# A graph layer on one core: five row slots for the pair fetches, look-ups between query products, message groups of the sums over two steps, weights read back flat

## The chip, the cores and the metric

The kernel runs on one core of a Trainium2 chip. TensorE (PE) multiplies matrices, VectorE (DVE) and ScalarE (ACT) work element by element, GpSimd (POOL) also issues the indirect DMAs, and SyncE (SP) issues plain ones. The metric is the device time of one execution in microseconds (us), the median of some runs.

## The reference, cut to what matters

50,000 nodes of 128 features, 25,000 edges sorted by `dst`, 4 heads:

```python
key   = (x[dst] @ Wk + bk)                     # per edge
msg   = (x[src] @ Wm + bm)
query = (x[src] @ Wq + bq) / sqrt(DH)
scores = sum(query * key, per head)
e = exp(scores - segment_max(scores, src)[src])
alpha = e / segment_sum(e, src)[src] * count(src)[src]
out = segment_sum(msg * alpha, dst)            # one row per node
h = relu(batchnorm(out @ W1 + b1))             # mean and variance over all nodes
y = layernorm(x + h @ W2 + b2)
```

A source node that has one edge gets alpha = 1 whatever its score. So scores are computed only for edges whose source occurs more than once.

## The kernel before

The 25,000 edges are 196 tiles of 128, in 28 groups of 7 tiles (`GROUPS`, `U`, `GW` = 896 edges). The kernel goes through these stages:

- **Lists.** DVE sorts the sources and finds 42 tiles of pairs (`PT`), edges that share a source. Beside it POOL fetches the rows x[src] of message groups 0 to 14 (`EARLY`) with one indirect DMA for each tile (line 583), PE turns them (`flip`, 1719) and multiplies by Wm (`wide`, 1714 and 1715), ACT copies between (728, 733).
- **Pairs.** 18 blocks (`BLOCKS`) of 7 tiles: 6 of queries (`is_query`), then 12 of keys, two for each query block. POOL fetches a block into row slot `k % 2` of `rows` and waits before block k until block k - 2 has been turned by PE (`p_turned`). PE turns it, ACT copies it to `ringA` (768), PE multiplies. For key blocks DVE multiplies query and key (1510), and PE sums by head (`score_heads`, 1861). The key rows are x[dst], and dst is known only through a look-up: for each of 42 units (two tile columns) PE spreads positions (`tell`, 1840), DVE makes a one-hot (1471), PE multiplies it with the dst table (`find`, 1851), and DVE picks the value (`choose`, 1479). All seven units of a query block stand ahead of that block's wait for its rows and its `flip`.
- **Softmax.** A chain of DVE scans and small PE turns over 42 x 128 pairs, with messages 15 to 19 between. POOL fetches those rows and the first 4 tiles of `REST` (`MID_SOFTMAX`). `REST` is the 56 tiles of message groups 20 to 27.
- **Weights to their edges.** The weights of pair columns 0 to 23 (`SENT`) go out as 48 indirect DMAs of POOL to `alpha_d` (660). The other 36 tile columns (`placed`) are laid into PSUM by PE from one-hots that DVE makes (1524, 1526, 1921). SP then waits for all sends and reads `alpha_d` back in four DMAs straight into `whole`, whose rows have 28 values and 4 of padding (474). DVE adds the laid ones (`add_laid`, 1533). DVE splits the first quarter into three bf16 parts, POOL the other three (393 to 399).
- **Sums.** For each group g PE expands the weights over features (`expand`, 1931), DVE multiplies (`weigh`, 1550) and does a running sum (`scan`, 1565), and PE multiplies by W1 (`first_layer`). In groups 0 to 5 (`BLANK`) DVE masks the product (`keep`, 1571). From group 6 on POOL masks the sums first (681) and follows this with one or two fetches of `REST`, until none is left. `EXTRA` names the steps in which a late message group is turned and multiplied too: `extra_turn` after the step's product, then at the next step `extra_wide` ahead of `first_layer`, which waits for the finished message (`m_kept`). Both use the PSUM half that the next `first_layer` writes. ACT squares and moves the products (787, 792, 794) and makes the extra copies (742, 746).
- **Batch norm, edges, dense turns.** From there on DVE adds, takes statistics and scales 28 chunks of nodes (1676, 1651, 1689), while POOL scatters the edge rows (705).

Each engine's work stands in program order, and semaphores join the engines. A waiting instruction holds all behind it on its engine.

Of the kernel before, what the change touches and what calls it, by code (L numbers as in the profile page):

```python
# [17 lines left out]
H = 4  # L18
DH = D // H
EPS = 1e-5  # L20
P = 128
TILES = -(-E // P)
U = 7
# [16 lines left out]
BLOCKS = 3 * PG  # L40
UNITS = PT
EARLY = 15
PLACE = 13
SHADE = 20
EXTRA = {3: 20, 6: 21, 9: 22, 12: 23, 15: 24, 18: 25, 21: 26, 24: 27}
BLANK = 6
REST = [(g, k) for g in range(SHADE, TILES // U) for k in range(U)]
MID_SOFTMAX, BEHIND_WEIGHTS, AHEAD_OF_ENDS = 4, 10, 28
QUERIES = 20
LOOK = 26  # L50
SENT = 24
WIDE = SORT + P
ROOM = 8224
LOW = -1.0e30
# [52 lines left out]
def build(nc, x, src, dst, Wk, bk, Wm, bm, Wq, bq, W1, b1, gamma, beta, W2, b2, y):  # L107
    ctx = ExitStack()
    with ctx:
# [3 lines left out]
        def sem(name):  # L113
            return ctx.enter_context(nc.semaphore(name))
# [169 lines left out]
        dst_split, unit_told, hot_made, unit_found, chosen = (  # L284
            sem(n) for n in ("dst_split", "unit_told", "hot_made", "unit_found", "chosen"))
        counts_made = sem("counts_made")
        p_in = [sem(f"p_in{h}") for h in range(2)]
        p_turned, px_kept, p_made, q_kept, qk_made, s_made, s_kept = (
            sem(n) for n in ("p_turned", "px_kept", "p_made", "q_kept", "qk_made", "s_made", "s_kept"))
        gen_ready, gen_in, gen_pe, gen_act, gen_dve, gen_done, gen_out = (  # L290
# [69 lines left out]
        def group(t, g):  # L360
            return t[:, g * GW:(g + 1) * GW]

        free_slots = [2 + (EARLY + i) % 3 for i in range(3)] + [0, 1]

        def slot_of(g):
            return 2 + g % 3 if g < EARLY else free_slots[(g - EARLY) % 5]
# [11 lines left out]
        def is_query(k):  # L378
            return k < PG
# [42 lines left out]
        def _(sp):  # L422
# [47 lines left out]
                sp.dma_start(nodes(z_d, c), zring[:, 0:2, :].rearrange("p a n -> p (a n)")).then_inc(zeroed, 16)  # L470

            sp.wait_ge(a_out, 16 * 2 * SENT)
            for n in range(4):
                sp.dma_start(whole[:, n * U:(n + 1) * U, 0:U * H],
                             alpha_d.rearrange("(p g t) h -> p g (t h)", p=P, t=U)[:, n * U:(n + 1) * U, :])\
                  .then_inc(a_in[n], 16)
            sp.wait_ge(at_split, 1)
            sp.wait_ge(rest_split, 3)
# [50 lines left out]
        def _(pool):  # L529
# [51 lines left out]
            def fetch(slot, table, t, done, first=0, past=U):  # L581
                for k in range(first, past):
                    pool.indirect_dma_start(out=rows[:, slot, k * D:(k + 1) * D], out_offset=None, in_=x[:, :],  # L583
                                            in_offset=column(table, t + k)).then_inc(done, 16)

            def fetch_messages(g):
                last = slot_before(g)
                if last is not None:
                    pool.wait_ge(m_turned, last + 1)
                if g >= EARLY and slot_of(g) < 2:  # L590
                    pool.wait_ge(p_turned, BLOCKS)
                fetch(slot_of(g), src_i, g * U, m_in[slot_of(g)])

            pool.wait_ge(indexed, 1)
# [21 lines left out]
            step.n, step.local = before  # L616
            with pool.Else():
                for k in range(BLOCKS):
                    if k >= 2:
                        pool.wait_ge(p_turned, k - 1)  # L620
                    n = k - PG
                    if is_query(k):
                        fetch(k % 2, pair_i[:, 0, :], k * U, p_in[k % 2])
                    else:
                        pool.wait_ge(keys_set, n + 1)
                        fetch(k % 2, pair_i[:, 1 + n % 2, :], (n // 2) * U, p_in[k % 2])
                step.skip(SORT)

            for g in range(EARLY, SHADE):
# [87 lines left out]
        def _(act):  # L717
# [64 lines left out]
            def square(g):  # L782
                if g >= 2:
                    act.wait_ge(squares, g - 1)
                if g < BLANK:
                    act.wait_ge(h_kept, g + 1)
                    act.activation(zring[:, 2 + g % 2, :], group(big, g), ACT.Square,
                                   accum_out=sums[:, 1, g:g + 1]).then_inc(squares, 1)
                    return
                h = PS[2 * (g % 2) + 1][:, 0:GW]  # L790
                act.wait_ge(h_made, g + 1)
                act.activation(zring[:, 2 + g % 2, :], h, ACT.Square,
                               accum_out=sums[:, 1, g:g + 1]).then_inc(squares, 1)
                act.activation(group(big, g), h, ACT.Identity,
                               accum_out=sums[:, 0, g:g + 1] if g < GROUPS - 1 else None)\
                   .then_inc(h_moved, 1)
# [7 lines left out]
            for g in range(GROUPS - 2):  # L804
                if g == 1:
                    keep_weights(3)
                if g in EXTRA:
                    extra_turned(EXTRA[g], g)
                square(g)
                if g in EXTRA:  # L810
                    extra_made(EXTRA[g], g)

            late = act.value_load(late_i[0:1, 0:1], min_val=0, max_val=ROWS + 2)

# [77 lines left out]
        def _(dve):  # L892
# [637 lines left out]
            def add_laid(n):  # L1530
                dve.wait_ge(a_in[n], 16)
                v = whole[:, n * U:(n + 1) * U, 0:U * H].rearrange("p g (t h) -> p g t h", h=H)
                dve.tensor_tensor(v, v, laid.rearrange("p (h g t) -> p g t h", h=H, t=U)[:, n * U:(n + 1) * U],
                                  ALU.add).then_inc(laid_added, 1)
            dve.wait_ge(spread_used, len(placed))
            add_laid(0)
# [173 lines left out]
        def _(pe):  # L1710
# [116 lines left out]
            with pe.Else():  # L1827
# [17 lines left out]
                def find(u):  # L1845
# [7 lines left out]
                                             start=half == 0, stop=half == 1)  # L1853
                    last.then_inc(unit_found, 1)

                def score_heads(n):
                    pe.wait_ge(qk_made, n + 1)
                    if n >= 2:
                        pe.wait_ge(s_kept, n - 1)
                    for k in range(U):  # L1860
                        last = pe.matmul(pair_ps(PG + n)[1][:, GW + k * H:GW + (k + 1) * H],
                                         ringB[:, n % 2, k * P:(k + 1) * P], heads[:, :], start=True, stop=True)
                    last.then_inc(s_made, 1)
# [2 lines left out]
                tell(1)  # L1866
                for k in range(BLOCKS):
                    p = k % 2
                    if is_query(k):
                        for u in range(k * U, (k + 1) * U):  # L1870
                            find(u)
                            if u + 2 < UNITS:
                                tell(u + 2)
                    pe.wait_ge(p_in[p], 16 * U * (k // 2 + 1))
                    if k <= PG:
                        hold(pe, "pe", px_kept, k)
                    elif k == PG + 1:
                        pe.wait_ge(hot_made, UNITS)
                        pe.wait_ge(chosen, 2 * UNITS)
                    if k >= 2:  # L1880
                        pe.wait_ge(px_kept, k - 1)
                    flip(pair_ps(k)[0], rows[:, p, :]).then_inc(p_turned, 1)
                    if k > PG:
                        score_heads(k - 1 - PG)
                    pe.wait_ge(px_kept, k + 1)
                    if k <= PG:
                        hold(pe, "pe", q_kept, k)
                    elif k >= PG + 2:
                        pe.wait_ge(s_kept, k - PG - 1)
                    wide(pair_ps(k)[1], wq if is_query(k) else wk, ringA[:, p, :]).then_inc(p_made, 1)  # L1890
                score_heads(2 * PG - 1)
                pe.wait_ge(s_kept, 2 * PG)
                pe.wait_ge(px_kept, BLOCKS)
# [41 lines left out]
            def first_layer(g):  # L1935
                p = g % 2
                if g < BLANK:
                    pe.wait_ge(run_sums, g + 1)
                else:
                    pe.wait_ge(ended_made, g + 1 - BLANK)  # L1940
                if g == GROUPS - 1:
                    pe.wait_ge(ended_half, 1)
                kept_h(pe, g - 1)
                if g - 1 in EXTRA:
                    pe.wait_ge(m_kept, EXTRA[g - 1] + 1)
                wide(PS[2 * p + 1], w1, ringB[:, p, :] if g < BLANK else ended[:, p, :]).then_inc(h_made, 1)

            def turn_weights(n):
# [17 lines left out]

            def extra_wide(g, at):
                pe.wait_ge(mx_kept, g + 1)
                wide(PS[2 * (1 - at % 2) + 1], wm, ringA[:, 0, :]).then_inc(m_made, 1)

            pe.wait_ge(mx_kept, SHADE)
# [3 lines left out]
            def sums_turns():  # L1975
                turn_weights(0)
                expand(0)
                expand(1)
                turn_weights(1)
                turn_weights(2)  # L1980
                pe.wait_ge(at_kept, 3)
                for i in range(GROUPS):
                    if i + 2 < GROUPS:
                        expand(i + 2)
                    if i - 1 in EXTRA:
                        extra_wide(EXTRA[i - 1], i - 1)
                    if i == 2:
                        pe.wait_ge(at_kept, 4)
                    first_layer(i)
                    if i == 1:  # L1990
                        kept_h(pe, 1)
                        turn_weights(3)
                    if i in EXTRA:
                        extra_turn(EXTRA[i], i)

                pe.wait_ge(total_ready, 1)
                pe.matmul(PS[2][:, 0:1], w1[:, :], bn[:, 10:11], start=True, stop=True).then_inc(total_made, 1)
# [97 lines left out]
```

## Time and profile before

| | us |
|---|---|
| median of 3 runs (831.53 to 839.5) | 834.79 |
| the profiled execution | 832.67 |
| its span | 830.9 |
| PE busy, of the span | 579.0 (70%) |
| DVE busy | 601.4 (72%) |
| POOL busy | 600.8 (72%) |
| ACT busy | 290.0 (35%) |

Outside the span lie 1.8 us. The mean granted clock of PE is 0.826 of full speed. The shares are means over stages which have different limits, so the profile is to be read stage by stage. The stages before run from 0 to 150 us (lists), 150 to 340 (pairs), 340 to 378 (softmax), 378 to 447 (weights), 447 to 567 (sums), 567 to the end (batch norm, edges, dense turns).

### The profile page before, as it was taken

Reading aid. Unit: us, or ns where it says so; the run is one execution under the profiler, and the core shown is the slowest. Engines: PE = TensorE matmul, PEld = TensorE weight load, DVE = VectorE, ACT = ScalarE, POOL = GpSimd, SP = SyncE. Lnnn points to the kernel's source line nnn. Section 1 sums busy time; section 2 is a strip of 40 time slices with the busy share of each in tenths; the row PEclk is TensorE's granted clock in tenths of the full one; section 3 lists DMA queues with packets and bytes.
Section 4 is the critical chain, followed back from the end, with each engine's and each line's share of the span. In section 5 each row is a group of like instructions: output and inputs, shape, how many; then the busy total and the mean of one; then the engine's idle time right before and its main releaser. Section 6 shows DMA issues by size and latency. Waiting matters only on the chain. (4 is left out here: it accounts for less than half of the span.)

```text
span 830.9 us, 9105 instructions
## 1 busy us (share of the span) xinstructions
PE 579.0 (70%) x2350; PEld 349.3 (42%) x2350; DVE 601.4 (72%) x1963; ACT 290.0 (35%) x532; POOL 600.8 (72%) x681
## 2 busy tenths in 40 slices
PE   1555555467667777758994778776887887878873
PEld 1232223244445555524442344434645454545641
DVE  5999998676721111487994988874599999999877
ACT  0112211101111000122001346664567676766634
POOL 7777777745677777777777779973777777777770
PEclk9996555678976655567997989998999999999786
DMA  2545444411111222358302547632599999999945
GB/s 62 172 142 176 149 137 137 140 30 42 45 51 52 54 53 49 95 180 307 113 2 41 159 127 204 191 131 103 178 342 394 367 387 363 377 379 383 373 183 196
DMA packets 47770, 146.77 MB, mean 177 GB/s; under 512 B 17023, under 2 KB 25036, under 8 KB 47708
## 3 DMA queue, kind: packets, MB, share of 16 engines
q1 hardware_dynamic: 22776, 71.74, 25.3%
q10 hardware_dynamic: 7172, 44.14, 13.1%
q0 software_dynamic: 17760, 30.20, 13.1%
q8 instruction: 22, 0.36, 0.2%
q14 instruction: 40, 0.33, 0.1%
HBM read 84.96 MB, written 64.24 MB: 180 GB/s over the span
## 5 line engine op out<-in xcount | busy, mean ns | idle before, releaser
L583 POOL DMA_INDIRECT rows<-in_x,src_i x196 | 193.0, 985 | 58.9 <-issue 55.8
L705 POOL DMA_INDIRECT z_d<-big,out_i x182 | 178.9, 983 | 64.4 <-issue 54.0
L583 POOL DMA_INDIRECT rows<-in_x,pair_i x126 | 120.5, 956 | 58.3 <-issue 38.4
L1719 PE MATMUL ps<-ident,rows 128*128 128x128 f32 x322 | 63.9, 359 | 65.1 <-DMA rows<-in_x,src_i 40.5
L1719 PEld LDWEIGHTS ps<-ident,rows 128*128 128x128 f32 x322 | 50.7, 186 | 98.2 <-DMA rows<-in_x,src_i 54.8
L855 ACT ACTIVATE room<-room,lnsm 128x128 f32<-128x128 f32 x208 | 82.4, 481 | 2.2 <-DVE lnsm L1684 2.2
L768 ACT ACTIVATE ringA<-ps 128x896 f32<-128x896 f32 x18 | 16.5, 916 | 141.8 <-PE ps L1719 141.8
L1651 DVE BATCH_NORM_STATS2 lnst<-room 128x6 f32<-128x128 f32 x322 | 64.6, 278 | 0.8
L1714 PE MATMUL ps<-ringA,wm 128*128 128x512 f32 x56 | 48.6, 963 | 21.4 <-ACT ringA L728 17.2
L2026 PE MATMUL ps<-w,ringA 128*128 128x128 f32 x378 | 60.5, 309 | 0.0
L1676 DVE TENSOR_TENSOR room<-room,ps 128x512 f32<-128x512 f32 (+1 forms) x92 | 51.0, 613 | 12.8 <-PE ps L2039 12.8
L2026 PEld LDWEIGHTS ps<-w,ringA 128*128 128x128 f32 x378 | 59.5, 222 | 1.9
L2039 PE MATMUL ps<-rows,ident 128*128 128x512 f32 (+1 forms) x114 | 55.6, 576 | 3.4 <-DMA rows<-z_d 3.4
L1921 PE MATMUL ps<-ringB,zring 128*128 128x512 f32 (+1 forms) x144 | 56.6, 520 | 1.5 <-DVE ringB L1526 0.8
L660 POOL DMA_INDIRECT alpha_d<-gs,back_i x48 | 46.8, 974 | 14.6 <-issue 14.3
L728 ACT ACTIVATE ringA<-ps 128x896 f32<-128x896 f32 x20 | 18.3, 916 | 92.1 <-PE ps L1719 92.1
L681 POOL TENSOR_TENSOR zring<-ringB,room 128x896 f32<-128x896 f32 (+1 forms) x22 | 41.2, 1873 | 11.4 <-PE ps L1715 5.8
L2023 PE MATMUL ps<-flags 96*128 96x512 bf16 (+1 forms) x54 | 21.1, 390 | 38.1 <-ACT big L834 35.0
L1526 DVE TENSOR_SCALAR ringB<-cols,room,gs 128x196 f32<-128x196 f32 x144 | 47.6, 392 | 0.0
L2035 PE MATMUL ps<-flags 96*128 96x512 bf16 (+1 forms) x112 | 42.5, 379 | 4.4 <-DVE room L1676 4.4
L733 ACT ACTIVATE big<-ps,bmc 128x896 f32<-128x896 f32 x20 | 20.1, 1006 | 68.6 <-PE ps L1715 68.6
L1479 DVE SCALAR_TENSOR_TENSOR ps<-cols,room,ps 128x196 f32<-128x196 f32 x84 | 31.8, 422 | 15.1 <-PE ps L1851 15.1
(404 smaller groups left out, 1228.0 us busy)
## 6 DMA issues: line engine op xcount, KB each, us to landing
room<-in_x SPq DMA_DIRECT2D x22, 896.0 KB, 7.5
y<-room ACTq DMA_DIRECT2D x22, 896.0 KB, 6.7
z_d<-zring ACTq DMA_DIRECT2D x20, 896.0 KB
rows<-z_d SPq DMA_DIRECT2D x14, 896.0 KB, 8.9
z_d<-zring SPq DMA_DIRECT2D x8, 896.0 KB
ringB<-z_d SPq DMA_DIRECT2D x7, 896.0 KB
zring<-z_d SPq DMA_DIRECT2D x6, 896.0 KB, 12.9
room<-last_d SPq DMA_DIRECT2D x22, 224.0 KB, 3.6
```

What stands on the lines that cost most here:

```text
L583: pool.indirect_dma_start(out=rows[:, slot, k * D:(k + 1) * D], out_offset=None, in_=x[:, :], in_offset=column(table, t + k)).then_inc(don ...
L660: pool.indirect_dma_start(out=alpha_d[:, :], out_offset=column(back_i[:, a, :], t), in_=weight[:, a, t, :], in_offset=None, bounds_check=R ...
L705: pool.indirect_dma_start(out=z_d[:, :], out_offset=at, in_=group(big, g)[:, k * D:(k + 1) * D], in_offset=None, bounds_check=N - 1, oob_i ...
L855: ins = act.activation(row, row, ACT.Identity, bias=lnsm[:, p, 6, j:j + 1], scale=lnsm[:, p, 5, j:j + 1])
L1526: ins = dve.tensor_scalar(shares[:, i % 2, h * TILES:(h + 1) * TILES], cols[:, 0:TILES], place[:, 1, a, t:t + 1], weight[:, a, t, h:h + 1] ...
L1651: step(dve.bn_stats(lnst[:, p % 4, 6 * j:6 * j + 6], xin[p % 5][:, j * D:(j + 1) * D]))
L1676: dve.tensor_tensor(xin[h][:, a:b], xin[h][:, a:b], cells[i % 4][:, 0:b - a], ALU.add).then_inc(z_used, 1)
L1714: pe.matmul(out[:, 0:512], w[:, :], data[:, 0:512], start=True, stop=True)
L1719: last = pe.transpose(out[:, k * P:(k + 1) * P], data[:, k * P:(k + 1) * P], ident[:, :])
L1921: last = pe.matmul(laid[:, a:b], spot[:, i % 2, :], shares[:, i % 2, a:b], start=i == 0, stop=i == len(placed) - 1)
L2026: last = pe.matmul(out[:, k * D:(k + 1) * D], ringA[:, s % 2, k * P:(k + 1) * P], w2[:, :], start=False, stop=k == b - 1)
L2039: pe.matmul(cells[i % 4][:, 0:b - a], ident[:, :], zin[s % 4][:, a:b], start=False, stop=True).then_inc(z_moved, 1)
```

## The change

- Pair blocks use all five row slots in turn. Block k waits for block k - 5 to be turned; blocks 2 to 4 wait for the messages that had the slots. Messages from group 15 on take the slots in the order in which the last pair blocks free them.
- In a query block PE turns the rows first, then looks up three units, multiplies, and looks up the other four.
- POOL fetches 12 tiles of `REST` ahead of the sends, not 4; 18 ahead of the splits, not 10; 35 ahead of the masked sums, not 28.
- 46 sends, not 48; 38 laid columns, not 36.
- SP reads the weights back into `gs`, contiguous in both, and `add_laid` takes them from there into `whole`. It waits until the last laid column has read `gs`.
- `EXTRA` starts at step 2, not 3. The extra product stands behind the next `first_layer`, in the half that step has free, and the message must be finished one step later. ACT copies the turned rows between squaring and moving, and finishes the message a step later.

```diff
-EXTRA = {3: 20, 6: 21, 9: 22, 12: 23, 15: 24, 18: 25, 21: 26, 24: 27}
+EXTRA = {2: 20, 4: 21, 7: 22, 10: 23, 13: 24, 16: 25, 19: 26, 22: 27}
-MID_SOFTMAX, BEHIND_WEIGHTS, AHEAD_OF_ENDS = 4, 10, 28
+MID_SOFTMAX, BEHIND_WEIGHTS, AHEAD_OF_ENDS = 12, 18, 35
-SENT = 24
+SENT = 23
-        free_slots = [2 + (EARLY + i) % 3 for i in range(3)] + [0, 1]
+        pair_slots = [0, 1] + [2 + (EARLY + i) % 3 for i in range(3)]
+        free_slots = [pair_slots[(BLOCKS + i) % 5] for i in range(5)]
...
             sp.wait_ge(a_out, 16 * 2 * SENT)
+            sp.wait_ge(spread_made, len(placed))
             for n in range(4):
-                sp.dma_start(whole[:, n * U:(n + 1) * U, 0:U * H],
-                             alpha_d.rearrange("(p g t) h -> p g (t h)", p=P, t=U)[:, n * U:(n + 1) * U, :])\
+                sp.dma_start(gs[:, n * U * U * H:(n + 1) * U * U * H],
+                             alpha_d.rearrange("(p t) h -> p (t h)", p=P)[:, n * U * U * H:(n + 1) * U * U * H])\
                   .then_inc(a_in[n], 16)
...
-                if g >= EARLY and slot_of(g) < 2:
-                    pool.wait_ge(p_turned, BLOCKS)
+                if EARLY <= g < EARLY + 5:
+                    pool.wait_ge(p_turned, BLOCKS - 4 + g - EARLY)
...
-                    if k >= 2:
-                        pool.wait_ge(p_turned, k - 1)
                     n = k - PG
+                    if 2 <= k < 5:
+                        pool.wait_ge(m_turned, EARLY - 4 + k)
+                    if k >= 5:
+                        pool.wait_ge(p_turned, k - 4)
                     if is_query(k):
-                        fetch(k % 2, pair_i[:, 0, :], k * U, p_in[k % 2])
+                        fetch(pair_slots[k % 5], pair_i[:, 0, :], k * U, p_in[k % 5])
                     else:
                         pool.wait_ge(keys_set, n + 1)
...
@@ ACT
                 if g < BLANK:
+                    if g in EXTRA:
+                        extra_turned(EXTRA[g], g)
                     act.wait_ge(h_kept, g + 1)
...
+                if g in EXTRA:
+                    extra_turned(EXTRA[g], g)
                 act.activation(group(big, g), h, ACT.Identity,
...
-                if g in EXTRA:
-                    extra_turned(EXTRA[g], g)
                 square(g)
-                if g in EXTRA:
-                    extra_made(EXTRA[g], g)
+                if g - 1 in EXTRA:
+                    extra_made(EXTRA[g - 1], g)
...
@@ DVE, add_laid
-                dve.tensor_tensor(v, v, laid.rearrange("p (h g t) -> p g t h", h=H, t=U)[:, n * U:(n + 1) * U],
+                sent = gs[:, n * U * U * H:(n + 1) * U * U * H].rearrange("p (g t h) -> p g t h", t=U, h=H)
+                dve.tensor_tensor(v, sent, laid.rearrange("p (h g t) -> p g t h", h=H, t=U)[:, n * U:(n + 1) * U],
...
@@ PE
+                def look_up(first, past):
+                    for u in range(first, past):
+                        find(u)
+                        if u + 2 < UNITS:
+                            tell(u + 2)
...
-                    if is_query(k):
-                        for u in range(k * U, (k + 1) * U):
-                            find(u)
-                            if u + 2 < UNITS:
-                                tell(u + 2)
-                    pe.wait_ge(p_in[p], 16 * U * (k // 2 + 1))
+                    pe.wait_ge(p_in[k % 5], 16 * U * (k // 5 + 1))
...
-                    flip(pair_ps(k)[0], rows[:, p, :]).then_inc(p_turned, 1)
+                    flip(pair_ps(k)[0], rows[:, pair_slots[k % 5], :]).then_inc(p_turned, 1)
+                    if is_query(k):
+                        look_up(k * U, k * U + 3)
...
                     wide(pair_ps(k)[1], wq if is_query(k) else wk, ringA[:, p, :]).then_inc(p_made, 1)
+                    if is_query(k):
+                        look_up(k * U + 3, (k + 1) * U)
...
                 if g - 1 in EXTRA:
-                    pe.wait_ge(m_kept, EXTRA[g - 1] + 1)
+                    pe.wait_ge(mx_kept, EXTRA[g - 1] + 1)
+                if g - 2 in EXTRA:
+                    pe.wait_ge(m_kept, EXTRA[g - 2] + 1)
...
             def extra_wide(g, at):
                 pe.wait_ge(mx_kept, g + 1)
+                kept_h(pe, at)
...
-                    if i - 1 in EXTRA:
-                        extra_wide(EXTRA[i - 1], i - 1)
                     if i == 2:
                         pe.wait_ge(at_kept, 4)
                     first_layer(i)
+                    if i - 1 in EXTRA:
+                        extra_wide(EXTRA[i - 1], i)
```

## Rows read from the trace of the kernel before

**Rows 1.** Busy time of each engine by stretch; then clock, DMA share, GB/s.
```profile
231.00:329.00 98.00, 73.26 (x264) 50.77 (x265) 13.52 (x21) 11.76 (x13) 72.65 (x77) 0.65 0.20 51
482.00:564.00 82.00, 64.21 (x301) 35.10 (x301) 66.84 (x47) 51.42 (x95) 67.33 (x50) 0.96 0.56 161
564.00:831.00 267.00, 201.81 (x870) 131.29 (x870) 220.24 (x892) 163.01 (x353) 183.10 (x186) 0.89 0.84 313
```
**Rows 2.** Line 583, pair fetches, 150 to 231 and 231 to 329: duration, idle causes.
```profile
L583 POOL DMA_INDIRECT rows<-in_x,pair_i x49: 938/944/2472, 150.2 to 228.6; - x49
  PE ps L1719: 18.3, 5
...
L583 POOL DMA_INDIRECT rows<-in_x,pair_i x77: 940/944/953, 231.1 to 327.8; - x77
  PE ps L1719: 1.6, 1
```
**Rows 3.** Line 1479, look-ups on DVE, with their wait; timeline of PE.
```profile
L1479 DVE SCALAR_TENSOR_TENSOR ps<-cols,room,ps x84: 416/422/428, 170.7 to 230.4; 128x196 f32<-128x196 f32 x84
  PE ps L1851: 15.1, 6
...
201.55 1.13 PE L1714 MATMUL ps<-ringA,wq 128*128 128x512 f32 x2 [1.01 <-ACT ringA L768]
```
**Rows 4.** Timeline of PE, one key block.
```profile
249.93 1.76 PE L1719 MATMUL ps<-ident,rows 128*128 128x128 f32 x7 [1.14 <-DMA rows<-in_x,pair_i]
...
256.17 1.49 PE L1715 MATMUL ps<-ringA,wk 128*128 128x384 f32 x2
```
**Rows 5.** Timeline of DVE and POOL: weights ready, first and last of 48 sends.
```profile
378.36 0.23 DVE L1519 TENSOR_SCALAR gs<-gs 128x144 f32<-128x144 f32 x1 [0.29 <-DVEq L337]
...
379.71 1.01 POOL L660 DMA_INDIRECT alpha_d<-gs,back_i  x1 [0.30 <-issue]
...
439.83 0.97 POOL L660 DMA_INDIRECT alpha_d<-gs,back_i  x1 [0.30 <-issue]
```
**Rows 6.** Read-back: timeline of SP, DVE and POOL; DMA issues, us to landing.
```profile
443.46 3.58 SPq L474 DMA_DIRECT2D sc<-alpha_d  x4
...
447.38 0.36 DVE L1533 TENSOR_TENSOR sc<-sc,ps 128x196 f32<-128x196 f32 x1 [7.77 <-DMA sc<-alpha_d]
...
448.63 0.37 POOL L393 CAST room<-sc 128x224 bf16<-128x224 f32 x1 [0.25 <-DVE sc L1533]
...
w<-in_L_gnn_W SPq DMA_DIRECT2D x2, 64.0 KB, 1.9
```
**Rows 7.** Timeline of POOL, the first masked sum (group 6).
```profile
482.47 1.89 POOL L681 TENSOR_TENSOR zring<-ringB,room 128x896 f32<-128x896 f32 x1 [2.96 <-issue]
```
**Rows 8.** Timeline of POOL and PE in the sums: masked sums, one extra group.
```profile
543.05 1.89 POOL L681 TENSOR_TENSOR zring<-ringB,room 128x896 f32<-128x896 f32 x1
547.37 1.89 POOL L681 TENSOR_TENSOR zring<-ringB,room 128x896 f32<-128x896 f32 x1
550.43 1.89 POOL L681 TENSOR_TENSOR zring<-ringB,room 128x896 f32<-128x896 f32 x1
...
563.84 1.47 POOL L681 TENSOR_TENSOR zring<-ringB,room 128x448 f32<-128x448 f32 x1 [4.83 <-PE ps L1715]
...
532.11 0.95 PE L1719 MATMUL ps<-ident,rows 128*128 128x128 f32 x7
...
534.07 1.12 PE L1714 MATMUL ps<-ringA,wm 128*128 128x512 f32 x2 [0.61 <-ACT ringA L742]
...
537.03 1.10 PE L1714 MATMUL ps<-zring,w 128*128 128x512 f32 x2 [1.19 <-ACT big L746]
```
**Rows 9.** PE alone by stretch: length, busy, granted clock, DMA share, GB/s.
```profile
441.50:450.00 8.50, 0.00 (x0) 0.74 0.55 96
450.00:457.00 7.00, 4.58 (x43) 0.59 0.01 3
457.00:470.00 13.00, 8.23 (x47) 0.98 0.62 186
```

More of the change, by code:

```diff
@@ L286, in build @@
         counts_made = sem("counts_made")
-        p_in = [sem(f"p_in{h}") for h in range(2)]
+        p_in = [sem(f"p_in{h}") for h in range(5)]
         p_turned, px_kept, p_made, q_kept, qk_made, s_made, s_kept = (
@@ L618, in _ @@
                 for k in range(BLOCKS):
-                    if k >= 2:
-                        pool.wait_ge(p_turned, k - 1)
                     n = k - PG
+                    if 2 <= k < 5:
+                        pool.wait_ge(m_turned, EARLY - 4 + k)
+                    if k >= 5:
+                        pool.wait_ge(p_turned, k - 4)
                     if is_query(k):
-                        fetch(k % 2, pair_i[:, 0, :], k * U, p_in[k % 2])
+                        fetch(pair_slots[k % 5], pair_i[:, 0, :], k * U, p_in[k % 5])
                     else:
                         pool.wait_ge(keys_set, n + 1)
-                        fetch(k % 2, pair_i[:, 1 + n % 2, :], (n // 2) * U, p_in[k % 2])
+                        fetch(pair_slots[k % 5], pair_i[:, 1 + n % 2, :], (n // 2) * U, p_in[k % 5])
                 step.skip(SORT)
```

## The prediction

> **What bounds the kernel now.** I read the page first: no engine is busy for more than 72% of the span, so the bound changes by stage. Then busy time by stretch [rows 1]. The last 267 us are DVE's (220 us busy) under a DMA share of 0.84. The change touches nothing there, so it can only start that stage earlier. From 231 to 329 us DVE is nearly idle, PE is busy for 73 us at a clock of 0.65, and POOL issues 77 fetches.
>
> The POOL rows of line 583 tell what that stretch obeys [rows 2]. 76 steps take 231.1 to 327.8, so one fetch takes 1.27 us all told, 0.94 busy and mostly 0.30 of issue. PE's waits there are on rows to land [rows 4]. So POOL's issue rate is the bound, and what counts is when POOL stands still: six times for `p_turned`, 18.3 + 1.6 us, 8.9 of it at once. Less six usual gaps of 0.30 that is 18.1 us. PE is late with its flip because seven look-up units stand ahead of it.
>
> POOL goes on without a pause through softmax and sends: the weights are ready at 378.4, the first send starts at 379.7, the last at 439.8 [rows 5]. Then comes a chain: SP's reads at 443.46, DVE's add at 447.38, POOL's splits at 448.63 [rows 6]. The first masked sum of POOL starts at 482.47 after 2.96 us idle, so there POOL waited for the running sum [rows 7]. After it POOL alternates 4.32 us (a mask and two fetches) and 3.06 (one fetch) [rows 8], 3.69 for a group, where DVE has 66.84/22 = 3.04 [rows 1]. POOL is the pace here, until group 27 waits 4.83 us for a late chain through PE.
>
> **Five slots, look-ups behind the flip.** I take the 18.1 us away if PE can follow. Look-ups: 84 picks from 170.7 to 230.4, with 15.1 us waiting for PE while it flips and multiplies [rows 3]. A unit costs DVE (59.7 + 0.5 - 15.1)/42 = 1.07 us. With the units on both sides of the product that wait mostly goes, and ACT's copy of 1.01 us, on which PE waits now, has three units beside it [rows 3]. A block then takes 7 x 1.07 and some 0.5 for gaps, 8.0 us, six of them 48: PE is through at 171 + 48 = 219. POOL reaches its 49th fetch, the end of key block 0, at 150.2 + 1.5 + 48 x 1.27 = 213 [rows 2], so from block 7 on PE is waiting for POOL again. A key block occupies PE from 249.93 to 257.66 at low clock, 7.7 us [rows 4], under POOL's 7 x 1.27 = 8.9; PE doesn't become the bound. Keys need `keys_set`: 3.5 units, 4 us for each block of 8.9 us, ready tens of us ahead. The new waits (blocks 2 to 4 for messages 12 to 14, blocks 5 on for k - 5, messages 15 to 19 for the last five blocks) are for flips one or more blocks back on a PE that keeps up: zero. Behind each stands POOL's whole queue, so one that did bind would cost in full. Bounds: -18.1; -9 if PE's query blocks keep their old length and slots only absorb part. I take -18.1. The softmax chain starts when the last block is scored, 18.1 earlier, so the weights are ready at 360.3.
>
> **Eight more fetches ahead of the sends.** These are on POOL's path. Beside softmax a fetch costs some 1.28 us (rows 2 have 1.27): +10.2. Sends start at 379.7 - 18.1 + 10.2 = 371.8, and now wait for POOL and not for the weights. **46 sends:** a send has (439.83 - 379.71)/47 = 1.28 us [rows 5], two less -2.6. The last ends 10.5 earlier than now, at 430.3. The 38 laid columns take DVE 38 x 1.7 = 65 us from 360.6, to 425: hidden under the sends, with 5 us to spare, and so SP's new wait costs nothing. If POOL's sends moved ahead by those 5 us, the laying would be late next.
>
> **Read-back.** Four DMAs with runs of 112 bytes: 3.92 us from issue to the add [rows 6]. Flat runs of 784 bytes have no row of that shape; nearest is a 64 KB load of plain rows, 1.9 us [rows 6]. Between 0 and -2.0; I take -1.8, nearest the flat row. Add: -12.3 in all, at 435.1. Between sends and splits POOL has six fetches as before (12 to 18, not 4 to 10), from 430.6 for 7.5 us. They end at 438.1, 3.0 behind the add, where now the splits start 1.3 behind it [rows 6]. That delays `at_kept` 3 and costs DVE about 0.8 us; the gentler extras before group 6 give 0.7 back. Zero together (-1 to +2).
>
> **First masked sum.** 482.47 - 12.3 = 470.2. POOL: splits from 438.1, 8.5 us, then 17 fetches of 1.26, to 468. It fits with 2 us to spare; each fetch more would cost 1.3.
>
> **The loop.** 21 fetches are left, not 28. At POOL's pace groups 6 to 19 take 7 x (4.32 + 3.06) = 51.7, to 521.9. The extra chain on PE now [rows 8]: flip at 532.11, product with Wm at 534.07, next `first_layer` at 537.03, 1.75 long, another at +1.97. I walk the new order from the end of `first_layer(i)`: copied message 2.0, `first_layer(i+1)` to 3.8, Wm product to 5.5 beside ACT's square and move (to 5.9), message made 6.9, `first_layer(i+2)` to 8.7, i+3 to 10.65. The old order gives 10.7 for three groups too. Splitting the work evens it out and shortens nothing, and both are under POOL's 11.06. What goes is the end: the last extra is at step 22, not 24. From group 20 on PE's chain is the pace, step 22 ends at 533.2, step 24 at 541.9, then expand, weigh and scan of group 27, 3.9 us, and its mask at 545.9 instead of 563.84 [rows 8]: 75.7 us for 81.4, -5.7. Bounds: -10.5 at DVE's pace throughout, 0.
>
> **Sum.** -18.1 + 10.2 - 2.6 - 1.8 + 0 - 5.7 = -18.0. Against the profiled execution, 832.67, this is 814.7. The median of the runs lies 2.1 higher, so I forecast 816 (own range 809 to 823).
>
> **Rivals.**
> - *PE holds the pair stage.* If query blocks still take about 9 to 10 us and key flips lag, half of the 18.1 stays: 825. For: PE's clock of 0.65 there [rows 1]. Against: 7.7 under 8.9 [rows 4].
> - *The loop goes at DVE's pace.* With seven fetches fewer, POOL's lag is caught up early: 5 us more, 811. Against: POOL still has three fetches for every two groups up to group 19.
> - *The split does nothing for the slots.* If the pair rows still come at the old rate (another wait, say `keys_set`), only +10.2 - 2.6 - 1.8 - 5.7 is left: 835. Against: picks run at 1.07.
> - *Slower: PE's clock in the sums.* PE does nothing from 441.5 to 450, starts again at 0.59 and has 0.98 by 457 [rows 9]. Now it would rest from 427 to 438, 2.5 us longer. If the half rate, 1.2 of 2.4 GHz, then stayed in the loop, the chain's PE part (flip 0.95, four products of 1.77) would grow by the ratio of flips, 1.76/0.95 [rows 4, 8]: +6.8 for three groups, of which POOL's slack of 0.4 is covered: 2.1 us a group. It decides from nine groups at low clock on; through all 22 it is +47, 863. Against: the clock came back within 7 us after 8.5 idle.
>
> The Trainium skill, "TensorE: Matmul & The Clock Gate", Part 1, has the throttled state as the default that activity releases, so idle time brings it back. By that rule the longer rest gives this last rival's start; the trace agrees at 450 (0.59) and shows it released again.
>
> **Chances.** Forecast 0.63, PE holds 0.12, DVE's pace 0.12, no slots 0.07, clock 0.06. About 1% (8.3 us) is what a measurement here can tell from no change. Faster by over 1% means under 826.4: forecast, DVE's pace and most of "PE holds", 0.86. Within 1%: 0.08. Slower: 0.06, the clock. The range takes in 811 less 3 and 825 plus 2: 808 to 827.
>
> **What would show it.** POOL at line 583 without `p_turned` waits, last pair fetch near 310. Weights ready near 360, first send near 372, last near 429. The first add 2 us after SP's issue. First mask near 470, group 27's near 546. The prediction is wrong if POOL idles between pair fetches, if softmax gets longer, if DVE still lays columns when the sends end, if the first mask waits for POOL's fetches, or if PE's clock falls in the loop.

## Result and the profile after

The changed kernel takes 812.82 us (median of 4 runs, 811.46 to 814.71), the kernel before 837.14 (4 runs, 831.53 to 840.57): ratio 0.9717, 95% interval 0.9654 to 0.9781. The forecast was 816, 808 to 827, faster. The profiled executions took 813.53 and 832.67 us, spans 811.8 and 830.9.

The pair fetches of the changed kernel in the summary of line 585 (583 before), 150 to 330 us, with the idle causes of POOL:

```profile
L585 POOL DMA_INDIRECT rows<-in_x,pair_i x126: 940/944/2491, 151.1 to 308.9; - x126
  PE ps L1726: 0.6, 2
```

The six waits of [rows 2] are gone: what is left is two usual gaps of 0.30. 126 starts now take 157.8 us, not 177.6. The look-ups, with DVE's wait for PE, answer to [rows 3]:

```profile
L1485 DVE SCALAR_TENSOR_TENSOR ps<-cols,room,ps x84: 408/423/542, 172.6 to 221.0; 128x196 f32<-128x196 f32 x84
  PE ps L1858: 4.5, 7
```

They end at 221.0 (219 was expected), waiting 4.5 us and not 15.1. Then weights, sends, read-back and splits, from the timelines of DVE, POOL and SP, against [rows 5, 6]:

```profile
359.37 0.24 DVE L1525 TENSOR_SCALAR gs<-gs 128x152 f32<-128x152 f32 x1 [0.29 <-DVEq L337]
...
370.83 1.01 POOL L664 DMA_INDIRECT alpha_d<-gs,back_i  x1 [0.30 <-issue]
...
428.36 0.97 POOL L664 DMA_INDIRECT alpha_d<-gs,back_i  x1 [0.30 <-issue]
...
431.42 1.74 SPq L476 DMA_DIRECT2D gs<-alpha_d  x4
...
433.48 0.36 DVE L1540 TENSOR_TENSOR sc<-gs,ps 128x196 f32<-128x196 f32 x1 [9.86 <-DMA gs<-alpha_d]
...
436.90 0.38 POOL L394 CAST room<-sc 128x224 bf16<-128x224 f32 x1
```

The add follows SP's issue after 2.06 us, 3.92 before; SP itself issues 3.06 us after the last send, 3.63 before. The weights are ready (359.61) 11.2 us before POOL turns to them: its fetches are in between. And the splits at 436.90 have no idle time in front of them: POOL comes late for them, by 2.5 us after the second add could have let it go. In the sums, POOL's masks (timeline, against [rows 7, 8]):

```profile
470.34 1.89 POOL L685 TENSOR_TENSOR zring<-ringB,room 128x896 f32<-128x896 f32 x1 [3.77 <-issue]
...
522.07 3.73 POOL L685 TENSOR_TENSOR zring<-ringB,room 128x896 f32<-128x896 f32 x2
527.26 1.88 POOL L685 TENSOR_TENSOR zring<-ringB,room 128x896 f32<-128x896 f32 x1 [1.46 <-DVE ringB L1572]
531.80 1.89 POOL L685 TENSOR_TENSOR zring<-ringB,room 128x896 f32<-128x896 f32 x1 [2.66 <-DVE ringB L1572]
...
545.79 1.47 POOL L685 TENSOR_TENSOR zring<-ringB,room 128x448 f32<-128x448 f32 x1 [1.36 <-DVE ringB L1572]
```

First mask 470.34 (470.2 expected), group 20's 522.07 (521.9), group 27's 545.79 (545.9). PE alone by stretch, with its granted clock, answers to [rows 9]:

```profile
427.00:437.50 10.50, 0.98 (x7) 0.65 0.28 72
437.50:444.00 6.50, 3.88 (x33) 0.50 0.05 13
444.00:457.00 13.00, 9.59 (x54) 0.88 0.56 182
...
482.00:500.00 18.00, 14.37 (x71) 1.00 0.64 196
```

After the longer rest PE starts at half rate (0.50, the 1.2 GHz level), has a mean of 0.88 and then 0.87 up to 470 us, and is at full rate in the loop.

### The profile page after: what moved, and what is told of

It is laid out like the page before. It is cut to its first block and busy times, and to the rows that moved or that the text cites. A ratio compares the mean times of both kernels' runs of the same rounds, so it can differ in the third digit from the quotient of the medians.

```text
span 811.8 us, 9145 instructions
## 1 busy us (share of the span) xinstructions
PE 566.1 (70%) x2358; PEld 342.7 (42%) x2358; DVE 605.7 (75%) x1973; ACT 289.9 (36%) x532; POOL 599.4 (74%) x679
## 5 line engine op out<-in xcount | busy, mean ns | idle before, releaser
L1933 PE MATMUL ps<-ringB,zring 128*128 128x272 f32 (+1 forms) x152 | 59.9, 521 | 1.3 <-DVE ringB L1532 0.5
L664 POOL DMA_INDIRECT alpha_d<-gs,back_i x46 | 44.8, 974 | 14.0 <-issue 13.7
L685 POOL TENSOR_TENSOR zring<-ringB,room 128x896 f32<-128x896 f32 (+1 forms) x22 | 41.2, 1876 | 14.6 <-DVE ringB L1572 10.6
L1532 DVE TENSOR_SCALAR ringB<-cols,room,gs 128x196 f32<-128x196 f32 x152 | 50.2, 391 | 0.0
L1506 DVE COPY gs<-ps 128x28 f32<-128x28 f32 x12 | 2.3, 188 | 52.4 <-PE ps L1874 52.4
```

The source lines that it names most:

```text
L685: pool.tensor_tensor(ended[:, g % 2, own], ringB[:, g % 2, own], last[g % 4][:, own], ALU.mult).then_inc(ended_made, 1)
L1532: ins = dve.tensor_scalar(shares[:, i % 2, h * TILES:(h + 1) * TILES], cols[:, 0:TILES], place[:, 1, a, t:t + 1], weight[:, a, t, h:h + 1] ...
L1933: last = pe.matmul(laid[:, a:b], spot[:, i % 2, :], shares[:, i % 2, a:b], start=i == 0, stop=i == len(placed) - 1)
```

## The experiments

What is compared is the profile, where one timeline shows each shift, and the median. "The changed kernel" has 812.8 us.

**e1: look-ups ahead of the flip again, five slots kept.**

```diff
+                    if is_query(k):
+                        look_up(k * U, (k + 1) * U)
                     pe.wait_ge(p_in[k % 5], 16 * U * (k // 5 + 1))
...
-                    if is_query(k):
-                        look_up(k * U, k * U + 3)
...
-                    if is_query(k):
-                        look_up(k * U + 3, (k + 1) * U)
```

> The changed kernel with all seven look-up units of a query block again ahead of its wait and flip; the five slots and all else stay. POOL can run ahead, so line 585 keeps its pace and ends near 309 us. PE is through with the queries at 177 + 6 x 10.1 = 238 instead of 220 and takes the key blocks with rows already there, at 5 to 7.7 us each under POOL's 8.75: it is 0 to 10 us late at the last block. Theory (POOL's queue is the line that counts): the weights come up to 10 us later, but POOL reaches the sends 11 us after the weights anyway; only the laid columns on DVE end later, up to 4 us behind the sends. Time +0 to +4 on the changed kernel's 813, 815. Rival (look-up order is what frees PE, slots alone don't help): most of 18 us comes back, 825 to 831.

Measured: 811.58 us, ratio 0.9732 (0.9690 to 0.9774). Last pair fetch 308.83, first send 370.77, last mask 545.18. The slots alone give everything; PE's lateness hides behind POOL's fetches.

**e2: two slots, new look-up order.**

```diff
-                    if 2 <= k < 5:
-                        pool.wait_ge(m_turned, EARLY - 4 + k)
-                    if k >= 5:
-                        pool.wait_ge(p_turned, k - 4)
+                    if k >= 2:
+                        pool.wait_ge(p_turned, k - 1)
...
-                        fetch(pair_slots[k % 5], pair_i[:, 0, :], k * U, p_in[k % 5])
+                        fetch(k % 2, pair_i[:, 0, :], k * U, p_in[k % 2])
```

> The changed kernel with two row slots for the pairs again and the new look-up order. Flips now follow every 8.3 us, under the 8.75 us that seven fetches take, so block k - 2 is turned when block k is due: only the first wait stays, 2 to 3 us (flip of block 0 at 172 against 169.4). Theory: +2.6 us, 816; slots and look-up order are two cures for one wait. Rival (the slots are what frees POOL): a wait of 1.5 to 3 us in each of six query blocks, +10 to +15, 825.

Measured: 819.39 us, ratio 0.9829 (0.9787 to 0.9872). The timeline of POOL has one wait left, and one gap of a kind that no five-slot kernel shows:

```profile
174.20 0.94 POOL L585 DMA_INDIRECT rows<-in_x,pair_i  x1 [5.52 <-PE ps L1724]
...
299.56 0.94 POOL L585 DMA_INDIRECT rows<-in_x,pair_i  x1 [2.11 <-issue]
```

The mechanism is as expected: later blocks don't wait. The time is not: 6.6 us above the changed kernel, where 2.6 were expected. The first wait is 5.52 and not 2 to 3, as the look-ups start later in this execution (171.8, where the kernel before had 168.9), and the gap of 2.11 was not foreseen. So the order alone gives about 16 of 22 us.

**e3: the pair part alone** (five slots and look-up order; constants, read-back and extras as before). **e4: the rest alone** (two slots, all look-ups ahead of the flip).

```diff
-MID_SOFTMAX, BEHIND_WEIGHTS, AHEAD_OF_ENDS = 12, 18, 35
+MID_SOFTMAX, BEHIND_WEIGHTS, AHEAD_OF_ENDS = 4, 10, 28
-SENT = 23
+SENT = 24
```

(e3, with `EXTRA`, its one-step form and the strided read as before; e4 has the edits of e1 and e2.)

> The kernel before with the pair part alone: five slots and the look-ups around the flip; 4, 10 and 28 fetches, 48 sends, strided read-back and the extra groups as before. Theory (POOL's queue is the line that counts, and the other edits move its work about without making it less): the whole gain, 19 us in the profile, first send near 361, first mask near 463.5, group 27's mask near 545; 818 against 837 or the changed kernel's time. Rival (the other edits bring part of it): the first send is as early, but 5 us or more of the gain are missing, 820 or more.

> The complement: the changed kernel with two slots and all look-ups ahead of the flip. POOL waits 18 to 20 us for flips again. Theory: +10.2 for eight fetches, -2.6 for two sends, -1.8 read-back, -5.7 loop: 0 against the kernel before, 835 to 837, first mask 482. Rival (POOL's order of fetches and the extras matter by themselves): 5 us faster than before, 830.

Measured: e3 813.10 us, ratio 0.9743 (0.9694 to 0.9791); e4 835.72 (10 runs), ratio 1.0002 (0.9964 to 1.0039). e3's POOL timeline:

```profile
308.35 0.94 POOL L584 DMA_INDIRECT rows<-in_x,pair_i  x1 [0.30 <-issue]
...
360.25 1.01 POOL L663 DMA_INDIRECT alpha_d<-gs,back_i  x1 [0.31 <-issue]
...
463.63 1.89 POOL L684 TENSOR_TENSOR zring<-ringB,room 128x896 f32<-128x896 f32 x1 [3.91 <-issue]
...
546.60 1.47 POOL L684 TENSOR_TENSOR zring<-ringB,room 128x448 f32<-128x448 f32 x1 [6.43 <-PE ps L1718]
```

Its first mask comes 6.7 us before that of the changed kernel, and its last one 0.8 after it: the loop takes 83.0 us, not 75.4, with seven fetches more and the extras in the old form. In time both theories are met: the pair part is the whole gain, and the rest, by itself, is nothing. One mark is not: e4's first mask is at 495.0, and 482 was expected. The last pair fetch of its profiled execution is 7.1 us later than before (334.85 for 327.78), and from there to the first mask it takes 5.5 us more (160.2 for 154.7). My own terms give +10.2 - 2.6 - 1.8 = +5.8 for that stretch, which the expected mark left out; the loop gives 5.9 back behind it (75.5 for 81.4).

**e5: the weights read back strided as before.**

```diff
-            sp.wait_ge(spread_made, len(placed))
...
-                sp.dma_start(gs[:, n * U * U * H:(n + 1) * U * U * H],
+                sp.dma_start(whole[:, n * U:(n + 1) * U, 0:U * H],
```

> The changed kernel with the weights read back as before, four strided DMAs straight into the sums' table and no wait for the laid columns. My sum gave the flat form 1.8 us. Theory (POOL's queue is the line): the first add comes 1.8 us later, at 435.3, but POOL is busy with its six fetches until 436.9 anyway and starts its splits then; the time stays within 0.5 us of the changed kernel's 812.8, the first mask at 470.3 to 470.8. Rival (the wait for the read-back is on the path): first mask at 472.2, 814.6.

Measured: 812.83 us, ratio 0.9746 (0.9710 to 0.9782). From last send to first mask it takes 43.2 us (426.80 to 469.98) for 42.0, but from last pair fetch to first mask 161.8 for 161.5, and the median is the same. The timelines of SP and DVE:

```profile
430.09 2.25 SPq L475 DMA_DIRECT2D sc<-alpha_d  x4
...
433.01 0.36 DVE L1538 TENSOR_TENSOR sc<-sc,ps 128x196 f32<-128x196 f32 x1 [9.97 <-DMA sc<-alpha_d]
```

The strided read takes 2.92 us to the first add here, against 3.92 before, 4.07 in e3 and 4.51 in e12. The flat one takes 2.03 to 2.69 in eight profiles, but 3.39 in e7 and 4.18 in e10. So the flat read is mostly the faster one, by an amount that these profiles don't fix, and the time doesn't show it.

**e6: extras at the old steps in the old form. e7: old form, new steps.**

```diff
-EXTRA = {2: 20, 4: 21, 7: 22, 10: 23, 13: 24, 16: 25, 19: 26, 22: 27}
+EXTRA = {3: 20, 6: 21, 9: 22, 12: 23, 15: 24, 18: 25, 21: 26, 24: 27}
...
-                    pe.wait_ge(mx_kept, EXTRA[g - 1] + 1)
-                if g - 2 in EXTRA:
-                    pe.wait_ge(m_kept, EXTRA[g - 2] + 1)
+                    pe.wait_ge(m_kept, EXTRA[g - 1] + 1)
...
+                    if i - 1 in EXTRA:
+                        extra_wide(EXTRA[i - 1], i - 1)
                     if i == 2:
                         pe.wait_ge(at_kept, 4)
                     first_layer(i)
-                    if i - 1 in EXTRA:
-                        extra_wide(EXTRA[i - 1], i)
```

> The changed kernel with the extra message groups at steps 3, 6, ... 24 in the old one-step form; 35 fetches stay ahead of the masks, 21 in the loop. Theory (POOL paces groups 6 to 19 in both forms, the form shows only behind): masks 6 to 20 keep 51.7 us, the last extra at step 24 holds up the multiplication of group 27, and its mask comes 1 to 3 us later than 545.8; 815. Rival (the two-step form is what shortens the loop): 5 us or more later, 818 or more.

> The changed kernel with the extra groups in the old one-step form, but at the new steps 2, 4, 7, ... 22. My walk gave both forms 10.7 us for three groups. Theory (it is where the last extra stands that counts, not the form): loop within 1 us of 75.4, 812 to 814. Rival (the two-step form earns the 3 us that undoing steps and form together cost): loop near 79, 816.

Measured: e6 815.65 us, ratio 0.9783 (0.9746 to 0.9819); e7 814.78, ratio 0.9731 (0.9692 to 0.9770). From first to last mask e6 takes 79.3 us (469.26 to 548.59), e7 78.6 (469.77 to 548.40), the changed kernel 75.4. In time e7 is 2.0 us above the changed kernel, with runs that overlap (813.56 to 815.53, and 811.46 to 814.71); the 3.2 us of the form are read from the timelines. Who waited for whom in e7, 470 to 546 us, in total, times, longest:

```profile
POOL zring L685 <- PE ps L1720: 6.3, 3, 2.7
POOL zring L685 <- DVE ringB L1570: 6.2, 5, 1.7
```

In the changed kernel POOL never waits for PE's product in this stretch, only for DVE. My expectation for e7 was wrong and its rival right: the steps give 0.7 us, the two-step form 3.2. For e6 the time was right and the path wrong: from the first mask to group 20's it takes 53.2 us, as the kernel before does (535.66 - 482.47), and not 51.7.

**e8: 4 fetches ahead of the sends. e9: 9, 15, 35. e10: 7, 11, 32.**

```diff
-MID_SOFTMAX, BEHIND_WEIGHTS, AHEAD_OF_ENDS = 12, 18, 35
+MID_SOFTMAX, BEHIND_WEIGHTS, AHEAD_OF_ENDS = 4, 18, 35   # e8
+MID_SOFTMAX, BEHIND_WEIGHTS, AHEAD_OF_ENDS = 9, 15, 35   # e9
+MID_SOFTMAX, BEHIND_WEIGHTS, AHEAD_OF_ENDS = 7, 11, 32   # e10
```

> The changed kernel with 4 fetches ahead of the sends, not 12; 18 stay ahead of the splits, so 14 stand between sends and splits. The sends start 10 us earlier, near 360.7, and end near 419.3; the laid columns on DVE end near 425 and SP reads then, add near 427.5. Theory (POOL's work up to its splits is the same, only in another order): splits at 436.9 as now, first mask 470.3 or up to 1 us earlier, 812 to 813. Rival (the end of the sends is what the sums wait for): first mask 6 us earlier, 807.

> The changed kernel with 9, 15 and 35 fetches ahead of sends, splits and masks, not 12, 18 and 35: three fetches move from in front of the sends to behind the splits, where POOL now stands still for 3.8 us before its first mask. Theory: sends end 3.7 us earlier, near 425.5, just behind the laid columns; splits near 433.2, first mask near 466.7, then the loop as now; 809.2. Rival (the laid columns or the clock of PE hold it up): no gain, 813.

> The changed kernel with 7, 11 and 32 fetches ahead of sends, splits and masks; 24 are left for the loop, where POOL stood still for 10.6 us behind its last fetch. Theory: the sends end near 423, with the laid columns; add near 427, splits near 428, first mask near 463; the three fetches more in the loop (until group 21) fall into POOL's idle time while PE's chain paces groups 20 to 22, so the loop keeps 75.4 us. 6 to 7 us less than the changed kernel, 806; 3 to 4 less than with 9, 15 and 35. Rival (the loop is POOL's to its end): three fetches cost 3.7 us there, 810.

Measured: e8 812.46 us, ratio 0.9744 (0.9707 to 0.9781); e9 809.93, ratio 0.9712 (0.9683 to 0.9742); e10 806.51, ratio 0.9625 (0.9596 to 0.9655). e8 has the add at 425.30, 8.2 us before the changed kernel, and the splits at 436.84, where they were: the order of POOL's work alone moves nothing. e10's timeline of POOL:

```profile
421.69 0.97 POOL L664 DMA_INDIRECT alpha_d<-gs,back_i  x1 [0.31 <-issue]
...
428.68 0.37 POOL L394 CAST room<-sc 128x224 bf16<-128x224 f32 x1 [0.94 <-DVE sc L1540]
...
463.71 1.90 POOL L685 TENSOR_TENSOR zring<-ringB,room 128x896 f32<-128x896 f32 x1
...
539.22 1.47 POOL L685 TENSOR_TENSOR zring<-ringB,room 128x448 f32<-128x448 f32 x1 [1.36 <-DVE ringB L1572]
```

The 3.77 us of idle before the first mask are gone, and the loop still takes 75.5 us with three fetches more, since they fall where PE's chain is the pace. It is the fastest version, 29.9 us under its own runs of the kernel before and 6.3 under the changed kernel's median, with no overlap of their runs (805.05 to 806.97, and 811.46 to 814.71).

**e11 and e12: the look-ups 8.5 us late, in the changed kernel (five slots) and in the kernel before (two slots).**

```diff
+                for _ in range(8):
+                    step(dve.memset(ringB[:, 0, :], 0.0))
+                    step.settle()
                 dve.sem_inc(counts_made, 1)
```

> The changed kernel with eight fills of 128x896 on DVE right before it releases the look-ups, so that they start some 5 to 8 us late. Theory (the kernel before varies by 9 us from run to run because POOL's first wait takes up every lateness of the look-ups, and five slots cover that): POOL has no wait, last pair fetch at 309, 0 to 1 us slower than the changed kernel, 813. Rival (the look-ups are on the path in both): 5 to 8 us slower, 819.

> The kernel before with the same eight fills. Theory: POOL's first wait grows by the whole delay, 8.9 to 15 or 17 us, and the time by as much: 841 to 843 against 835. Rival (lateness there is covered as well): 835.

Measured: e11 812.88 us, ratio 0.9712 (0.9673 to 0.9750); e12 845.06 (8 runs, 841.60 to 851.37), ratio 1.0098 (1.0063 to 1.0134), 8.6 us above its runs of the kernel before. A fill takes 0.81 us and 0.25 to settle, eight of them 8.5. POOL's first wait, in the timeline of e12, whose profiled execution was the slowest of its eight (851.37 us), and, for comparison, of e4, with 837.52 us and look-ups that also started late:

```profile
189.92 0.95 POOL L583 DMA_INDIRECT rows<-in_x,pair_i  x1 [20.38 <-PE ps L1722]
```
```profile
182.81 0.94 POOL L585 DMA_INDIRECT rows<-in_x,pair_i  x1 [13.37 <-PE ps L1724]
```

The last pair fetch of e12 comes 8.2 us after that of e4 (343.09 for 334.85). e11 has no such wait and its last pair fetch is at 308.73.

## Why the prediction was right, point by point

Between the same marks of the two profiles:

| stretch | before | after | difference | predicted |
|---|---|---|---|---|
| to the first pair fetch | 150.2 | 151.1 | +0.9 | 0 |
| first to last pair fetch | 177.6 | 157.8 | -19.8 | -18.1 |
| to the first send | 51.9 | 61.9 | +10.0 | +10.2 |
| first to last send | 60.1 | 57.5 | -2.6 | -2.6 |
| last send to first add | 7.6 | 5.1 | -2.4 | -1.8 |
| first add to first mask | 35.1 | 36.9 | +1.8 | 0 |
| first to last mask | 81.4 | 75.4 | -5.9 | -5.7 |
| last mask to the end | 267.1 | 266.0 | -1.1 | 0 |
| span | 830.9 | 811.8 | -19.1 | -18.0 |

**Pairs.** Right: POOL no longer stands still, PE follows. The 1.8 us beyond the 18.1 are a single gap of 2.12 us in the kernel before (timeline of POOL), which is missing after:

```profile
312.79 0.94 POOL L583 DMA_INDIRECT rows<-in_x,pair_i  x1 [2.12 <-issue]
```

I had counted it as part of POOL's pace. All four profiles with two slots have it once (e2 at 299.56, e4 at 319.83, e12 at 328.09), each time ahead of the 13th fetch from the end, and none of the ten with five. Why stays open. I priced slots and look-up order together; e1 and e2 show that either does most of it, and the slots all of it.

**Eight fetches, two sends.** Right to 0.2 us.

**Read-back.** The size was right and the conclusion was not. From SP's issue to the add it gained 1.9, and 0.6 more came from SP's issue, which followed the last send sooner. But POOL was still at its six fetches, so the stretch behind grew by 1.8; e8, whose add is 8.2 us earlier, has its first mask only 0.5 earlier (469.80). I had seen that POOL would be late and set it off with the gentler extras; in e5 the time is the same without the flat read.

**Loop.** The sum was right (-5.9 for -5.7) by a reason that failed, so its nearness is luck: "Splitting the work evens it out and shortens nothing", and the whole 5.7 put down to the last extra at step 22. By e6 and e7, fewer fetches give 2.0 us (81.4 to 79.3), the earlier steps 0.7 and the split 3.2; each is the difference of two profiles, and the split was not run at the old steps. My walk was one of the steady state, with POOL ahead. In e7 POOL loses 2.1 us up to group 20 (53.8 for 51.7) and 1.1 behind it, waiting for a `first_layer` that stands behind the extra message.

The 2.0 us of the fetches are a wait for rows that the walk didn't have. In the kernel before (timelines of POOL and PE) the last flip of an extra group waits until POOL's last fetch has landed:

```profile
552.48 0.99 POOL L583 DMA_INDIRECT rows<-in_x,src_i  x1 [0.16 <-issue]
...
555.62 0.98 PE L1719 MATMUL ps<-ident,rows 128*128 128x128 f32 x7 [1.47 <-DMA rows<-in_x,src_i]
```

That is 73.2 us after the first mask. In e6, with the same steps and form, the last fetch is at 521.42, and the flip at 540.40 is 71.1 us after the first mask.

The walk also left out that PE of the kernel before is at half rate at the start of the loop. In the timelines of PE, the first product with W1 behind the first mask, before and after:

```profile
484.41 2.08 PE L1714 MATMUL ps<-zring,w 128*128 128x512 f32 x2 [1.38 <-POOL zring L681]
```
```profile
473.28 1.10 PE L1721 MATMUL ps<-zring,w 128*128 128x512 f32 x2 [1.42 <-ACT big L750]
```

In the 8 us from the first mask on, the granted clock is 0.57 or 0.58 before, in e3, e6 and e12, and 1.00 in all nine profiles with the two-step form; e7 has 0.92, and 0.87 in the next 8 us. All five with the old form have such a slow product there, and they lose 1.5 to 2.1 us by group 20; the nine have none and take 75.4 to 75.5 us for the loop. So part of what e7 puts down to the form may come through the clock. No run separates the two. In e3 and e12 the last message's product is slow as well (2.07 and 1.99 us for 1.12 before), and their loops, of the same form, steps and number of fetches as before, take 83.0 and 83.2 us for 81.4. So the 2.0 us too hang on the execution that was profiled.

**The whole.** The sum has +10.2 - 2.6 - 1.8 - 5.7 = +0.1 beside the pairs, and e3 and e4 confirm that nothing. It holds because POOL has hardly a break from the first pair fetch to group 20's mask: a fetch put ahead of the sends costs there what it saves in the loop.

**The rivals.** "PE holds the pair stage" can't even be made to happen with the old order (e1) or 8.5 us of delay (e11). "The split does nothing for the slots" fell with the waits on line 585. "The loop goes at DVE's pace" did not come: groups 6 to 20 took 51.7 us, POOL's alternation as forecast. The clock did fall to half rate at the restart, as the Trainium skill's page "TensorE: Matmul & The Clock Gate", Part 1, would have it after idle time, and was back before the loop, at 1.00 from 470 us on. It was the kernel before that had the half rate inside its loop, at 0.57 in the first 8 us.

**Why the medians are 24 us apart and the profiles 19.** The kernel before varies by 9 us in its runs (831.5 to 840.6 here, 831.2 to 840.2 in a later series), the changed one by 3. e4, with the same pair stage as before, varies as much (831.56 to 840.45), and its profiled execution, 4.9 us longer than that of the kernel before, has 13.37 us in POOL's first wait for 8.94. e12 shows that with two slots a late start of the look-ups is paid in full, 8.6 for 8.5 us, and e11 that five slots swallow it. So the profile before was of a lucky execution, and I took the median only 2 us above it. That the other executions of the kernel before had longer first waits is argued from e4, since only one of them was profiled.

Why look-ups start at 168.9 in one execution and at 172.6 in another was not tried, but the timelines of PE show where 1.5 of the 3.7 us are: in the last early message. Its product with Wm and the first step of the look-ups (`tell`), before and in e4:

```profile
154.48 1.12 PE L1714 MATMUL ps<-ringA,wm 128*128 128x512 f32 x2 [1.01 <-ACT ringA L728]
...
168.88 0.61 PE L1840 MATMUL ps<-big,identb 84*128 84x128 bf16 x4 [0.81 <-DVEq L1465]
```
```profile
156.39 2.07 PE L1719 MATMUL ps<-ringA,wm 128*128 128x512 f32 x2 [1.01 <-ACT ringA L730]
...
172.58 0.61 PE L1845 MATMUL ps<-big,identb 84*128 84x128 bf16 x4 [0.81 <-DVEq L1469]
```

From 150 to 160 us the granted clock is 0.84 before and 0.52 in e4. Another 1.9 us are there when the product starts. Of the twelve profiles without fills, the seven with the fast product start their look-ups at 168.9 to 170.7, the five with the slow one at 171.8 to 172.8. Why the clock differs stays open.

## What to carry to other kernels

Ask of the queue that is never idle for long (here POOL's) how much of its time is standing still, and count only what removes that. Work moved along such a queue costs at its new place what it gave at the old one, until it falls into an idle stretch, as e10's fetches did: they filled the 3.8 us ahead of the first mask and 3.7 of the 10.6 us in the loop. Where a wait takes up the lateness of another engine, more buffers also make the time steadier, so one profile understates them.

## What the runs showed of the hardware

I had not expected that gap of 2.1 us in POOL's pair fetches, which the profile puts down to no other engine. Nor had I looked at how PE's clock differs between executions of nearly the same work: the same pair of 128x512 products took 1.12 us at one level and 2.07 at the other, the last early message had the one in seven profiles and the other in seven, and the start of the loop was at 0.57 or 0.58 of full speed in four profiles and at 1.00 in nine.
